# Cross-attention and an FP4 feed-forward block on eight cores: context halves used as they come, masks on GpSimd, output projection begun ahead, all gate and up products behind the attention

**Profiler page.** One profiled execution on the slowest core, in us unless ns is written; L12 is line 12 of the kernel. 1 busy time (PEld: TensorE's weight loads), 2 busy tenths in 40 slices (PEclk: granted clock), 3 DMA queues, 4 the chain that ended last, 5 costly groups with the idle time before them and its releaser, 6 DMA issues.

```text
span 166.9 us, 2764 instructions; the slowest of 8 cores (163.8 to 166.9 us)
## 1 busy us (share of the span) xinstructions
PE 143.4 (86%) x1068; PEld 71.9 (43%) x1068; DVE 106.9 (64%) x240; ACT 92.5 (55%) x119; POOL 25.3 (15%) x42
## 2 busy tenths in 40 slices
PE   7659689999986799999989989999697849998981
PEld 2227354344422234334423335344274625686650
DVE  1403747777599946768299996973187596698600
ACT  3004255437999685888678997867814222244210
POOL 3200000000039500042030005401001201112000
PEclk9987999999999999999999999999999996999999
DMA  5999997000000000000000000000000000000001
GB/s 144 205 223 263 262 350 266 19 2 0 4 0 0 0 6 0 0 4 0 0 4 0 0 4 0 0 4 0 0 2 0 0 31 4 0 0 31 31 4 37
DMA packets 2751, 7.93 MB, mean 48 GB/s; under 512 B 304, under 2 KB 1072, under 8 KB 2480
## 3 DMA queue, kind: packets, MB, share of 16 engines
q1 hardware_dynamic: 2448, 7.21, 15.4%
q10 hardware_dynamic: 288, 0.53, 1.3%
HBM read 7.21 MB, written 0.52 MB: 46 GB/s over the span
## 4 chain that ended last, share of the span: by engine, by line
PE 60%; DVE 18%; ACT 11%; DMA 5%; issue 3%; POOL 1%; SPq 0%; DVEq 0%; ACTq 0%
PE score L867 34%; PE bankM L867 13%; PE o_ps L867 11%; ACT prob L397 9%; DMA cT<-ctx 5%; DVE xn L504 2%; DVE wgu_raw L443 1%; DVE pk L531 1%; DVE wgu_raw L451 1%; DVE hid L683 1%; DVE hid L443 1%; DVE xq L631 1%; DVE oT L579 1%; POOL hid L306 1%; DVE hid L682 1%
## 5 line engine op out<-in xcount | busy, mean ns | idle before, releaser
L397 ACT ACTIVATE prob<-score,bsh 128x1024 f32<-128x1024 f32 x64 | 67.9, 1113 | 23.0 <-PE score L867 19.7
L867 PE MATMUL score<-qz,kT 32*128 32x512 f32 x256 | 36.7, 639 | 4.8 <-ACT prob L397 4.8
L867 PE MATMUL o_ps<-prob,v_aug 128*17 128x256 f32 x512 | 33.9, 382 | 2.2 <-ACT prob L397 1.3
L867 PEld LDWEIGHTS o_ps<-prob,v_aug 128*17 128x17 f32 x512 | 11.9, 96 | 29.6 <-ACT prob L397 11.6
L867 PEld LDWEIGHTS score<-qz,kT 32*128 32x128 f32 x256 | 10.2, 183 | 17.8 <-ACT prob L397 14.2
L867 PE MATMUL score<-wguT,xqT 128*128 128x352 f32 x40 | 14.2, 512 | 0.2 <-ACT xqT L353 0.2
L867 PE MATMUL score<-wdT,hqT 128*128 128x256 f32 x48 | 11.3, 382 | 0.9 <-ACT hqT L363 0.9
L306 POOL TENSOR_TENSOR hid<-hid,qsc 128x352 f32<-128x352 f32 (+2 forms) x8 | 5.7, 709 | 42.2 <-DVE hid L683 34.0
L867 PEld LDWEIGHTS score<-wguT,xqT 128*128 128x128 f32 x40 | 8.3, 211 | 5.4 <-issue 2.3
L867 PEld LDWEIGHTS score<-wdT,hqT 128*128 128x128 f32 x48 | 9.0, 190 | 2.7 <-issue 1.5
L271 POOL TENSOR_SCALAR rstd<-mv 128x2 f32<-128x2 f32 x4 | 1.0, 258 | 52.8 <-DVE mv L497 44.8
(11 more groups left out here) (163 smaller groups left out, 202.8 us busy)
## 6 DMA issues: line engine op xcount, KB each, us to landing
mask_in<-mask SPq DMA_DIRECT2D x2, 1024.0 KB, 20.5
wgu_raw<-w_gate_up SPq DMA_DIRECT2D x2, 704.0 KB, 14.8
cT<-ctx SPq DMA_DIRECT2D x2, 512.0 KB, 9.3
wd_raw<-w_down SPq DMA_DIRECT2D x1, 768.0 KB, 23.1
xres<-x SPq DMA_DIRECT2D x2, 256.0 KB, 10.5
out<-xn SPq DMA_DIRECT2D x4, 128.0 KB, 1.9
wk_in<-w_k ACTq DMA_DIRECT2D x1, 257.0 KB, 4.2
wq_in<-w_q ACTq DMA_DIRECT2D x1, 257.0 KB, 9.3
```

Of the source, the lines that this page charges most:

```text
L397: nc.scalar.activation(prob[:, t % NPROB, 2 * p:2 * p + 2, :], score[:, u:u + 2, :], ACT.Exp, scale=SCALE, bias=bsh[:, hf, m, p:p + 1]).th ...
L867: return nc.tensor.matmul(out, lhsT, rhs, start=start, stop=stop)
```

**Old kernel.**

| what | value |
|---|---|
| median of 3 runs | 169.81 us (169.59 to 170.29) |
| the profiled execution's own time; span of its slowest core | 169.02 us; 166.9 us |
| spans of the 8 cores | 163.8 to 166.9 us |
| TensorE (PE) busy | 143.4 us, 86% of the span |
| VectorE (DVE) busy | 106.9 us, 64% |
| ScalarE (ACT) busy | 92.5 us, 55% |
| GpSimd (POOL) busy | 25.3 us, 15% |
| the chain that ended last | PE 60%, DVE 18%, ACT 11%, DMA 5% |

**Task.**

```python
x = x + xattn(layernorm(x), ctx, ctx, mask)   # q, k, v: x @ w.T + b
#   scores = q k^T / sqrt(16); where(mask == 0, -1e9, scores); softmax; @ v; @ w_o.T + b_o
x = x + ffn(layernorm(x))
#   fp4_linear(a, w) = quant(a) @ quant(w).T, quant: blocks of 16, scale = max|block| / 6, nearest FP4 value
#   gate, y = fp4_linear(x, w_gate), fp4_linear(x, w_up)       256 -> 704
#   out = fp4_linear(silu(gate) * y, w_down)                   704 -> 256
```

**Change tried.** The first half of ctx is issued first, x goes to the other queue, and the second half of ctx waits for the first. K of both head groups and V of the first two tiles are made from the first half at once; four V tiles are made before the loop instead of in it. The mask is multiplied together on GpSimd, in place of four looks on ScalarE. The identity and first half of the output projection of tiles 2 and 3 are issued in the last step. Gate and up of tile 0 leave steps 26, 28 and 30 and become two wide chunks in `TAIL`; GpSimd adds the residual of tiles 0 to 2 instead of a product with the identity. VectorE's order follows.

```diff
-    WARM = 18
+    WARM = 16
-    EARLY = {17: [("op", 0)], 18: [("op", 1)], 22: [("tq", 0)], 23: [("tq", 1)], 26: [("gu", 0, 0)], 28: [("gu", 0, 1)], 30: [("gu", 0, 2)]}
-    FLAG_AT = 25
-    LOOKS = [4, 5, 6, 7]
+    EARLY = {17: [("op", 0)], 18: [("op", 1)], 21: [("tq", 0)], 22: [("tq", 1)]}
+    FLAG_AT = 24
+    AHEAD = {2: 2, 3: 3}
-    TAIL = [(("gu", 1, 0), (2, 3)), (("op", 2), (0,)), (("op", 3), (1,)), (("gu", 1, 1), (4, 5)),
-            (("th", 0, 0), (6,)), (("th", 0, 1), (7,)), (("th", 0, 2), (6,)), (("dn", 0), (0,)), (("tq", 2), (1,)), (("tq", 3), (7,)),
-            (("gu", 2, 0), (2, 3)), (("gu", 2, 1), (4, 5)), (("gu", 3, 0), (0, 1)), (("th", 1, 0), (6,)), (("th", 1, 1), (7,)),
-            (("dn", 1), (2,)), (("gu", 3, 1), (6, 7)), (("th", 2, 0), (3,)), (("th", 2, 1), (4,)), (("dn", 2), (5,)),
-            (("th", 3, 0), (2,)), (("th", 3, 1), (3,)), (("dn", 3), (0,))]
+    TAIL = [(("gu", 0, 0), (4, 5)), (("op", 2), (AHEAD[2],)), (("op", 3), (AHEAD[3],)), (("gu", 0, 1), (0, 1)),
+            (("gu", 1, 0), (6, 7)), (("tq", 2), (2,)), (("tq", 3), (3,)), (("gu", 1, 1), (4, 5)),
+            (("th", 0, 0), (2,)), (("th", 0, 1), (3,)), (("dn", 0), (0,)),
+            (("gu", 2, 0), (6, 7)), (("gu", 2, 1), (2, 3)), (("th", 1, 0), (1,)), (("th", 1, 1), (4,)), (("dn", 1), (5,)),
+            (("gu", 3, 0), (0, 1)), (("gu", 3, 1), (6, 7)), (("th", 2, 0), (4,)), (("th", 2, 1), (2,)), (("dn", 2), (3,)),
+            (("th", 3, 0), (5,)), (("th", 3, 1), (4,)), (("dn", 3), (2,))]
+    ADDED = [0, 1, 2]
...
             def load(dst, src, s):
                 sp.dma_start(dst, src).then_inc(s, 16)
 
-            load(xres[:, 0:2, :], io["x"][:, 0:2, :], x_loaded[0])
-            for u in range(2):
-                load(cT[:, u], io["ctx"][:, u], ctx_loaded[u])
+            load(cT[:, 0], io["ctx"][:, 0], ctx_loaded[0])
             load(wvT[:], io["w_v"], wv_loaded)
+            sp.wait_ge(ctx_loaded[0], 16)
+            load(cT[:, 1], io["ctx"][:, 1], ctx_loaded[1])
...
             pool.wait_ge(neg_ready, 1)
-            for u in range(HALVES):
-                pool.wait_ge(mv_ready, u + 1)
-                inv_std(mv[:, 2 * u:2 * u + 2, 1], rstd[:, 2 * u:2 * u + 2], eps_added, rstd_ready, u)
+            pool.wait_ge(mv_ready, 1)
+            inv_std(mv[:, 0:2, 1], rstd[:, 0:2], eps_added, rstd_ready, 0)
+            for u in range(2):
+                pool.wait_ge(mask_loaded[u], 16)
+                nc.gpsimd.tensor_tensor(mask_in[:, 2 * u, :], mask_in[:, 2 * u, :], mask_in[:, 2 * u + 1, :], ALU.mult).then_inc(mask_seen, 1)
+            pool.wait_ge(mask_seen, 2)
+            nc.gpsimd.tensor_tensor(lows[:], mask_in[:, 0, :], mask_in[:, 2, :], ALU.mult).then_inc(mask_seen, 1)
+            n = S2
+            while n > 256:
+                n //= 2
+                pool.wait_ge(mask_seen, 3 + (S2 // (2 * n)).bit_length() - 1)
+                nc.gpsimd.tensor_tensor(lows[:, 0:n], lows[:, 0:n], lows[:, n:2 * n], ALU.mult).then_inc(mask_seen if n > 256 else lows_ready, 1)
+            pool.wait_ge(mv_ready, 2)
+            inv_std(mv[:, 2:4, 1], rstd[:, 2:4], eps_added, rstd_ready, 1)
...
             scale_weight(5)
+            def add_residual(t):
+                f_freed(pool, FI[(0, "dn", t)])
+                nc.gpsimd.tensor_tensor(y[:, t, :], y[:, t, :], x2[:, t, :], ALU.add).then_inc(y_added, 1)
+
+            factors(1)
             scaled_back(0)
             scaled_back(1)
             scaled_back(2)
-            factors(1)
-            for n in range(3, len(BY_POOL)):
-                scaled_back(n)
+            add_residual(0)
+            scaled_back(3)
+            scaled_back(4)
+            scaled_back(5)
+            add_residual(1)
+            scaled_back(6)
+            add_residual(2)
...
             load(wk_in[:], io["w_k"], wk_loaded)
+            load(xres[:, 0:2, :], io["x"][:, 0:2, :], x_loaded[0])
             load(wq_in[:], io["w_q"], wq_loaded)
...
             act.wait_ge(k_kept, 1)
             square_k(0, score[:, 0, :])
+            act.wait_ge(k1_kept, 1)
+            nc.scalar.activation(ksq[:, 1, 0:512], score[:, 1, :], ACT.Square, bias=bk[:, 1:2]).then_inc(k1_squared, 1)
             act.wait_ge(xt_filled, 1)
             nc.scalar.copy(xT[:, 0].rearrange("p c s -> p (c s)"), score[:, 2, :]).then_inc(xt_kept, 1)
-            act.wait_ge(k_filled, 3)
-            square_k(768, score[:, 3, 0:256])
-            act.wait_ge(k_kept, 2)
-            square_k(512, score[:, 1, 0:256])
             act.wait_ge(q_filled, 1)
             nc.scalar.activation(qsq[:, 0, 1, :], score[:, 5, 0:SH], ACT.Square, bias=bq[:, 1:2]).then_inc(q_squared, 1)
             act.wait_ge(qz_ready, 1)
             nc.scalar.activation(qsq[:, 0, 0, :], score[:, 4, 0:SH], ACT.Square, bias=bq[:, 0:1]).then_inc(q_squared, 1)
+            act.wait_ge(k_filled, 3)
+            square_k(768, score[:, 2, 0:256])
+            act.wait_ge(k_kept, 2)
+            square_k(512, score[:, 3, 0:256])
...
                 if p == 1:
                     for st in EARLY.get(t, []):
                         evac((0,) + st)
-                    if t in LOOKS:
-                        look(LOOKS.index(t))
-
...
             scaled(1)
-            weight((2, 3), 1, 4)
+            weight((2, 3), 1, 3)
             o_step(0)
-            weight((0, 1), 8, 9)
+            weight((2, 3), 3, 4)
             dve.wait_ge(xt_filled, 2)
             nc.vector.tensor_copy(xT[:, 1].rearrange("p c s -> p (c s)"), bankM[:]).then_inc(xt1_kept, 1)
+            weight((0, 1), 8, 9)
...
             weight((4, 5), 3, 6)
             o_step(2)
             flag_out()
-            weight((4, 5), 6, 8)
+            weight((4, 5), 6, 9)
+            o_step(3)
             hidden(0, 0)
-            front(0, 0)
-            back(0, 0)
-            weight((4, 5), 8, 9)
-            hidden(0, 1)
-            front(0, 1)
-            back(0, 1)
-            o_step(3)
-            hidden(0, 2)
-            front(0, 2)
             project(2)
             project(3)
-            back(0, 2)
+            hidden(0, 1)
+            inputs(1, True)
+            front(0, 0)
             hidden(1, 0)
+            front(0, 1)
+            back(0, 0)
+            front(1, 0)
+            back(0, 1)
             hidden(1, 1)
-            inputs(1, True)
-            front(1, 0)
+            back(1, 0)
             front(1, 1)
-            back(1, 0)
             hidden(2, 0)
+            back(1, 1)
             front(2, 0)
-            back(1, 1)
             hidden(2, 1)
+            back(2, 0)
+            front(2, 1)
             hidden(3, 0)
-            front(2, 1)
-            back(2, 0)
             front(3, 0)
             back(2, 1)
             hidden(3, 1)
...
@@ -948,11 +967,13 @@
                 if k == FI[(0, "gu", 0, 0)]:
+            def op_ahead(t):
+                bank = score[:, AHEAD[t], :]
+                pe.wait_ge(exp_done, 2 * SETS - 2)
+                pe.wait_ge(xres_ready, t + 1)
+                mm(bank[:, 0:D], ident[:], xres[:, t, :], True, False)
+                pe.wait_ge(wo_loaded, 16)
+                pe.wait_ge(o_norm, G - 1)
+                mm(bank[:, 0:D], on[:, 0, t * P:(t + 1) * P], woT[:, 0, :], False, False)
+
             def down(st, th):
                 k, t = FI[st], st[2]
-                bank = f_bank_of(k)
+                bank, added = f_bank_of(k), not st[0] and t in ADDED
                 if th[3] == 0:
                     f_freed(pe, EARLIER[k][0])
-                    f_freed(pe, FI[(st[0], "op", t)])
-                    mm(bank[:, 0:D], ident[:], x2[:, t, :], True, False)
+                    if not added:
+                        f_freed(pe, FI[(st[0], "op", t)])
+                        mm(bank[:, 0:D], ident[:], x2[:, t, :], True, False)
                     pe.wait_ge(wd_ready, 2)
                 f_freed(pe, FI[th])
                 for j in blocks_in(th):
-                    ins = mm(bank[:, 0:D], hqT[:, t, j, :], wdT[:, j, :], False, j == IK - 1)
+                    ins = mm(bank[:, 0:D], hqT[:, t, j, :], wdT[:, j, :], added and j == 0, j == IK - 1)
...
             def side(t, slot):
                 if slot == 0:
                     if t == 0:
-                        pe.wait_ge(n_taken, 2)
-                        bounds(1, 0, (0,))
-                        project_v(0)
-                        project_v(1)
-                    elif t in (1, 2, 3, 4, 5):
-                        if t == 1:
-                            pe.wait_ge(v_taken, 3)
-                        elif t <= 3:
-                            pe.wait_ge(k1_kept, t - 1)
-                        else:
-                            pe.wait_ge(n_taken, t)
-                        project_v(t + 2)
+                        bounds(1, 0, (0,), o_ps)
+                        pe.wait_ge(n_taken, 1)
+                        project_k(bankM[:], 1, 1).then_inc(k1_filled, 1)
+                    elif t == 1:
```

(183 more changed lines are left out.)

41 lines of the change are left out of this document (18 added, 23 removed), and 6 rows, old and new, of the table BY_ACT.

**Outcome.** New time over old: 1.106, so slower.

The changed kernel takes 187.4 us (median of 4 timed runs, 187.1 to 190.0) against 169.7 us: a ratio of 1.106 (95% interval 1.101 to 1.111). It is slower by 17.7 us, outside the range. In each of six executions one or two neighbouring pairs of cores (0 and 1, 2 and 3, 4 and 5, 6 and 7) ran at a mean granted clock of 0.80 to 0.88; of 15 executions of the kernel before none had a core under 0.949. That is part of the result here and not a disturbance of it.

The account below looks back on a forecast made before the run. Bounds in turn: loads until the first exponential, TensorE and ScalarE alternating through 32 steps, then a tail of VectorE and TensorE handing work over. 3 + 3 + 4 - 2 = 8 us off 169.8 gave 161.8 us, range 156.5 to 167.

Parts of the forecast that it names:

- I count the tail 2 us longer: Tail: nearly full VectorE gains work, part of it repaid by earlier inputs of tiles 2 and 3; 2 us lost.
- the added passes: Tail, VectorE: two wide chunks of six passes each, some 6 us, less the narrow chunk already there.
- eight gate and up products in the tail: Tail, TensorE: gains eight products of 0.512 us, 4.1 us.
- the prediction's terms: TensorE in the tail: gains 4.1 us, loses 2.7 us from three residual and four output projection products.
- The prediction's strongest other way: Second half of ctx no earlier, moved work costs the tail 10 us on saturated VectorE: about 172 us; slower had 0.06.
- Gate and up leave three steps, I count 4 us: Loop: tile 0's gate and up leave three steps, 1.92 us each for the first two, less ScalarE's floor; 4 us gained.
- The first exponential 3 us earlier: Prologue: K and V of ctx's first half are made while the second travels; first exponential 3 us earlier.
- "3 us" together with the mask looks: Loop: four V tiles, half of the second K and four mask looks leave; ScalarE then limits; 3 us gained.

Follow-up runs that it names:

- the prologue part alone: Kernel before with only the new load order, projections, early side work and VectorE order up to the second `o_step`; warm-up kept: median 181.0 us.
- the tail part alone: Kernel before with only GpSimd masks and residual, output projection begun ahead, tile 0's gate and up behind the attention, new tail order: 183.2 us, ratio 1.083.

**Why the prediction was wrong.**

The main cause of the measured 17.7 us is two things of nearly the same size. Without any fall of the clock to 0.81, the changed kernel is slower because tile 0's gate and up products were moved behind the attention; and the denser start, led in by the warm-up products, brings the granted clock of pairs of cores down to 0.81 for most of the run. In steps, each measured: the new prologue without warm-up products took 164.8 us (169.5 before, -4.7); with the gate and up products moved too 174.4 us (+9.7); with masks and residual on GpSimd and the output projection ahead too 176.7 us (+2.2); with the 16 warm-up products, which makes it the whole change, 187.4 us (+10.7).

The clock was not in the sum. The prediction read every duration at the full clock, for all cores. The trace before gave no warning: no core had a mean under 0.979. In the changed kernel TensorE does 16 warm-up products from 1 us on and then, after a pause of 1.8 us, the K projections of both head groups at the full rate; at 12.8 us, before the V projections begin, the clock of core 5 falls from 1.00 to 0.81, and at 13.0 us that of core 4. The products of the loop then stretch from 639 to 763 ns (scores) and from 382 to 440 ns (with V). Cores 4 and 5 took 185 us where core 3 took 171. With the prologue part alone the kernel took 163.0 us in the one execution without such a pair and about 181 in the five others; without the warm-up products it took 164.8, and no pair fell. The kernel before with 34 warm-up products in place of 18 took 170.3 us, and no core had a mean under 0.959: of what was tried, only the warm-up and the new prologue together bring the clock down at the start.

The Trainium skill, "TensorE: Matmul & The Clock Gate", section "Seeing it yourself", describes a current limit that sets a die to 13/16 of the clock (1.95 GHz) once three of its cores run dense products, and holds it while the load lasts. The level agrees with the measured 0.81, and so does the holding (0.80 from 24 to 124 us on core 5). That a whole die falls agrees only in part: cores 6 and 7, of the same die, had 0.987 and 0.941, but in single executions all four cores of a die fell (0.82 to 0.83 with the prologue part alone). Why one pair falls and another does not, no run here shows.

"I count the tail 2 us longer" is the term of the sum that was mis-sized most: it measured 8.8 us on a core without the fall (47.7 to 56.5 us from the last exponential to the end). VectorE's busy time there rose from 29.2 to 35.2 us. Of these 6.0 us the added passes, at what such passes took before and less the narrow chunk, are 3.8; the prediction had that about right. The other 2.2 are passes that became longer: the two rounding passes that read ScalarE's magnitudes (624 and 627 ns in the mean, before 520 and 524) and the small scale product (337 for 262 ns); each of the ten longer ones ran beside a GpSimd product (one of 0.89 us at 156.6 us beside two of 0.79 and 1.01), and of the fourteen others only one did. TensorE's part was miscounted: the prediction let it gain eight gate and up products in the tail, but the trace has 64 of them there in place of 48 (22.5 us busy for 16.8), and TensorE's busy time as a whole rose by 4.3 us (38.0 to 42.4), where the prediction's terms give 1.4.

What was missing besides, as the trace reads, is the order. All of VectorE's work for tile 0 now has to be done behind the attention, together with the inputs of tiles 2 and 3, and TensorE's program puts the gate and up products of tile 2 behind tile 0's down projection. In the changed kernel on core 3 (length, busy us of PE, PEld, DVE, ACT, POOL; clock, DMA):

```profile
120.00:130.00 10.00, 6.51 (x22) 3.85 (x21) 8.53 (x22) 3.33 (x9) 1.12 (x3) 0.94 0.00 1
130.00:136.00 6.00, 3.25 (x8) 1.55 (x6) 5.73 (x15) 1.90 (x5) 1.31 (x2) 0.78 0.00 0
136.00:143.40 7.40, 7.00 (x25) 5.56 (x26) 2.84 (x6) 1.69 (x4) 1.08 (x3) 0.79 0.01 2
```

First TensorE waits for VectorE (3.25 busy of 6), then VectorE for TensorE (2.84 busy of 7.4). The means of 0.78 and 0.79 are not the state of 0.81: behind TensorE's idle time the clock is at 0.50 from 129 to 132 us and again from 136 to 139, and at 1.00 between. These stretches are not what makes the tail long: core 6 had only one of them, as most cores had before, and its tail took 57.2 us. That the order is the reason is read from the trace; no run kept the move and changed the order.

The prediction's strongest other way was a time of about 172 us: the second half of ctx comes no earlier, while the moved work costs the tail 10 us on a saturated VectorE. It had the tail nearly right, and the second half did land later (12.5 us, before 11.5). But it got only the chance for slower, 0.06, and it tied the two together: with the old prologue and the old loads, the tail part alone made the tail just as long (56.7 to 58.5 us).

"Gate and up leave three steps, I count 4 us" gave 1.1 us on the slowest core: with the new prologue and no warm-up, the loop took 88.5 us without these products and 89.6 with them. The last steps did gain: from the first exponential of step 22 to the end of the last it took 23.5 us instead of 28.0 on a core that stayed at 1.00. But the transposes of tile 0's inputs now come a step earlier, TensorE waits there for VectorE's rounding of them (until 89.4 us in the changed kernel), and steps 20 and 21 took 6.6 us instead of 4.7. On five of the eight cores a stretch of 3.4 us at 0.50 follows that wait, and their loops took 88.5 us, those of the three others 87.0.

"The first exponential 3 us earlier" did not come: it started at 23.6 us against 22.8 on core 3, and on seven of the eight cores 0.8 to 5.2 us later than before. The first half of ctx did land 2.2 us earlier (7.9 against 10.06 us), but the chain then waited for the bias of V, which landed at 16.6 us. The prologue part gained all the same, in the loop: from the first exponential to the end of the last it took 89.6 us in place of 96.4, since the V tiles and half of K were made before; that term, "3 us" together with the mask looks, was too small.

The masks on GpSimd were not priced at all. On core 3 (start us, duration us):

```profile
28.81 2.40 POOL L292 TENSOR_TENSOR mask_in<-mask_in 128x1024 int32<-128x1024 int32 x1 [1.24 <-DMA mask_in<-mask]
28.83 2.41 DVE L461 TENSOR_SCALAR wsc<-wsc 128x44 f32<-128x44 f32 x2
```

Two tiny VectorE instructions, at 174 ns the median of their kind, take 2.41 us beside one GpSimd product of 2.40 us, and the V tile behind them holds TensorE until 32.2 us. The Trainium skill, "SBUF — State Buffer", section "Who interferes with whom", says that the two engines share a pair of ports, that a VectorE instruction in a mode with two ports, which `tensor_scalar` can enter, contends with GpSimd for it, and that the one that comes second waits for the whole instruction; the trace agrees (2.41 us beside 2.40). This is where the 2.2 us lie: without the warm-up, steps 2 and 3 of the loop (counted from 0) took 8.1 to 10.8 us on the eight cores with the masks on GpSimd and 6.2 us on each with the looks on ScalarE, while the tails with residual and output projection changed (56.7 to 57.6 us) were no longer than without (57.5 to 58.0).

**What to carry to other kernels.**

Before moving work out of a loop into a tail, read who is full in the tail and in which order two engines there hand work to each other: 6 us more of busy time on the engine that others wait for became 9 us, and the loop gave back 1 to 3. Look at the granted clock of every core in every execution, not only of one, when TensorE's start is made denser; a warm-up that did no harm ahead of a sparse prologue cost 16 us (164.8 to 181.0) with a dense one. And a load ordered first helps only if what its consumer's program waits for next, here a small bias, comes with it.

**What was not expected of the hardware.**

The granted clock has a state of 0.81 between its levels of 0.50 and 1.00, and neighbouring cores enter it in pairs: 0.820 and 0.821 on cores 4 and 5 beside 0.987 on core 6; sometimes both pairs of a die do. Once there, a core stayed through 100 us of a loop whose products did not bring other cores of the same program there. Where TensorE started at half rate (6.10 us for the K products instead of 3.70), in the 14 executions of the three kernels that had the new prologue and no warm-up, no core had a mean under 0.948, and the three traces have no stretch at 0.81. Which product tips it, and why five of six executions of one program (the prologue part alone) had one or two such pairs and one had none, stays open.
